# Four attentions of a decoder: a new order of work on every engine, and transfers dealt anew to two queues

## The edit

One table of 200 places for the three softmax kinds and the linear one becomes three tables of 50 places, one per kind, with a list of places for each of the eight score matmuls, exponentials, maxima and masks. GpSimd's and SyncE's operations get places too; before, they stood in a fixed order. The transfers are dealt anew: in c0 and c1 the keys go from GpSimd's queue to SyncE's and one copy of the high queries from SyncE's to GpSimd's; in a0 the keys go to SyncE's; in a1 two copies of the high queries and the keys for the maxima go to GpSimd's, and one key part and the values to SyncE's. In a1 one PSUM bank is shared otherwise (`maxT`). Every arithmetic operation stays on its engine, and their number and sizes stay the same.

```diff
+SLOTS = 50
+
+PLACES = {
+    "linear": {
+        "pe": {"xnT": 0, "y0": 151, "scoresT": [68, 70, 74, 102, 104, 108, 111, 114], "values": [103, 106, 109, 112, 116, 117, 119, 123],
+                "outT1": 155, "qk": 7, "attT1": 160, "y1": 163, "outT0": 115, "v": 21, "attT0": 122},
+        "act": {"high": 0, "take1": 101, "lnT": -48, "features": -47, "rstd": -96, "take0": 55},
+        "dve": {"exp": [63, 65, 66, 68, 100, 103, 107, 108], "out1": 151, "stats": -48, "attT1": 154, "features": 5, "y1": 156, "norm": -41,
+                "out0": 110, "low": 11, "v": 12, "attT0": 114, "y0": 117},
+        "sp": {"high1": 0, "high0": -49, "keys": -48},
+        "pool": {"bias": 50, "low": 1, "values": 52},
+        "banks": [[('xnT', 0), ('k', 0)], [('q', 0), ('v', 0)]],
+    },
+    "cross": {
+        "pe": {"y1": 200, "scores": [51, 54, 58, 61, 64, 68, 71, 75], "scoresT": [113, 116, 119, 122, 126, 128, 132, 152], "xnT": 3,
+                "values": [120, 124, 127, 130, 155, 159, 162, 165], "outT0": 156, "qk": 7, "attT0": 160, "y0": 167, "outT1": 173,
+                "attT1": 179, "maxT": 81, "v": 33},
+        "act": {"exp": [108, 110, 111, 112, 113, 150, 153, 156], "maxT": 101, "take0": 152, "rstd": -46, "lnT": 5, "high": 7, "take1": 159},
+        "dve": {"max": [50, 52, 54, 56, 58, 60, 61, 63], "v": 51, "out0": 153, "attT0": 155, "low": 7, "y0": 159, "out1": 162, "norm": -36,
+                "attT1": 165, "stats": -84, "y1": 167},
+        "sp": {"keys": 50, "max_q": 1, "max_k": 2, "maxima": 53, "ctx": -96},
+        "pool": {"low": 0, "high1": 1, "values": 2, "bias": -47, "high0": 4},
+        "banks": [[('q', 0), ('v', 0)], [('xnT', 0), ('k', 0), ('maxT', 1)]],
+    },
+    "scrambled": {
+        "pe": {"maxT": 100, "scores": [51, 54, 58, 63, 67, 70, 73, 75], "scoresT": [121, 124, 126, 130, 132, 152, 156, 159],
+                "values": [129, 131, 134, 153, 161, 165, 168, 172], "xnT": 5, "outT1": 207, "qk": 10, "attT1": 212, "y1": 214, "v": 16,
+                "outT0": 169, "attT0": 177, "vback": 78, "y0": 183},
+        "act": {"maxT": 100, "exp": [109, 111, 112, 114, 151, 152, 156, 158], "lnT": 3, "take0": 154, "high": 5, "rstd": -43, "take1": 160,
+                "group_q": 13},
+        "dve": {"max": [50, 52, 54, 58, 60, 63, 65, 66], "y0": 201, "out1": 203, "group_v": 55, "attT1": 206, "low": 7, "y1": 209,
+                "norm": -39, "v": 12, "out0": 164, "attT0": 167, "spread": 68, "vback": 69, "group_k": 70, "stats": -79},
+        "sp": {"key_part0": 50, "maxima": 101, "max_q": 2, "key_part2": 3, "values": 4},
+        "pool": {"key_part1": 0, "bias": 51, "high1": 2, "max_k": -47, "high0": 4, "low": 5},
+        "banks": [[('xnT', 0), ('k', 0), ('vback', 1)], [('maxT', 2), ('q', 0), ('v', 0)]],
+    },
+}
...
-        SLOTS = 200
-
-        if cross:
-            AT = {"pe_scores": 207, "pe_scoresT": 465, "pe_xnT": 22, "pe_outT0": 629, "pe_values": [510, 530, 550, 570, 610, 630, 650, 670], 
-                "pe_attT0": 646, "pe_y0": 651, "pe_qk": 43, "pe_outT1": 712, "pe_v": 100, "pe_attT1": 764, "pe_y1": 801, "pe_maxT": 388, 
-                "act_exp": 460, "act_high": 23, "act_take1": 661, "act_rstd": -176, "act_take0": 565, "act_maxT": 362, "act_lnT": -14, 
-                "dve_max": 200, "dve_out0": 609, "dve_attT0": 627, "dve_y0": 664, "dve_low": 48, "dve_out1": 706, "dve_attT1": 742, 
-                "dve_stats": -219, "dve_v": 185, "dve_norm": -30, "dve_y1": 783}
-        else:
-            AT = {"pe_scores": 200, "pe_scoresT": 441, "pe_xnT": 2, "pe_outT0": 583, "pe_values": [484, 504, 524, 544, 584, 604, 624, 644], 
-                "pe_attT0": 625, "pe_y0": 646, "pe_qk": 67, "pe_outT1": 688, "pe_v": 109, "pe_attT1": 730, "pe_y1": 751, "pe_vback": 372, 
-                "pe_maxT": 373, "act_lnT": 0, "act_exp": 441, "act_features": 62, "act_high": 63, "act_take1": 664, "act_rstd": -75, 
-                "act_take0": 566, "act_maxT": 367, "act_group": 188, "dve_max": 200, "dve_mask": 441, "dve_out0": 602, "dve_attT0": 623, 
-                "dve_y0": 664, "dve_features": 65, "dve_low": 66, "dve_out1": 707, "dve_attT1": 728, "dve_stats": -90, "dve_v": 131, 
-                "dve_group_v": 332, "dve_norm": -47, "dve_group_k": 354, "dve_vback": 395, "dve_y1": 776}
-        if linear:
-            AT.update({"act_high": 83, "dve_low": 109})
...
+        def old_stacks_used(eng, s):
+            need(eng, scoresT_mm, s.back(1).count(8, 0))
+            pass_waits(eng)
+
...
+        def place_stacks(eng, at, t, slot):
+
+            if "ctx" in at and (s := due(t, slot, at["ctx"])):
+                load_ctx(eng, s)
...
                 def step(t):
-                    if cross:
-                        if live(t.back(2)):
-                            place_maxima(t.back(2))
-                        if live(t.back(1)):
-                            place_q(t.back(1))
-                        if live(t):
-                            place_for_maxima(t)
-                        if live(t.back(-1)):
-                            load_ctx(t.back(-1))
-                    elif scrambled:
-                        if live(t.back(2)):
-                            place_maxima(t.back(2))
-                        if live(t.back(1)):
-                            place_q(t.back(1))
-                        if live(t):
-                            place_for_maxima(t)
-                    else:
-                        if live(t.back(1)):
-                            place_q(t.back(1))
+                    for slot in range(SLOTS):
+                        place_stacks(sp, SP_AT, t, slot)
 
...
                 def step(t):
-                    if cross:
-                        if live(t.back(1)):
-                            place_keys(t.back(1))
-                        if live(t):
-                            place_high_queries(t)
-                        if live(t):
-                            add_bias(t)
-                        if live(t):
-                            extend_values(t)
-                        if live(t):
-                            place_low_queries(t)
-                    elif live(t):
-                        add_bias(t)
-                        place_keys(t)
-                        if scrambled:
-                            place_values(t)
-                        place_low_queries(t)
-                        if linear:
-                            extend_values(t)
+                    for slot in range(SLOTS):
+                        place_stacks(pool, POOL_AT, t, slot)
+                        if s := due(t, slot, POOL_AT["bias"]):
+                            add_bias(s)
+                        if not scrambled and (s := due(t, slot, POOL_AT["values"])):
+                            extend_values(s)
 
...
                 def scores_transposed(C, n):
                     b, g = divmod(n, 4)
                     if n == 0:
-                        pe.wait_ge(stack_high[C.ring], C.half(16 * n_sp, 1))
-                        pe.wait_ge(stack_low[C.ring], C.half(16 * n_pool, 1))
+                        wait_landed(pe, "stack", C, 1)
...
```

More of the change, by code:

```diff
@@ L148, in attention_phase, with wait_landed @@
         qhi_ready, qlo_ready, khi_ready, klo_ready = sem("qhi_ready"), sem("qlo_ready"), sem("khi_ready"), sem("klo_ready")
-        stack_high, stack_low = sem2("stack_high"), sem2("stack_low")
+        transfers = {"stack": {"high0": 4, "high1": 4, "low": 4, "keys": 3}, "max": {"max_q": 1, "max_k": 4},
+                     "key_parts": {"key_part0": 4, "key_part1": 4, "key_part2": 4}}
+        if scrambled:
+            transfers["max"] = {"max_k": 4}
+        per_queue = {use: {queue.engine: sum(n for name, n in sizes.items() if name in at) for queue, at in ((nc.sync, SP_AT), (nc.gpsimd, POOL_AT))}
+                     for use, sizes in transfers.items()}
+        landed = {use: {queue: sem2(f"{use}_{n}") for n, (queue, count) in enumerate(counts.items()) if count} for use, counts in per_queue.items()}
+        def wait_landed(eng, use, s, uses):
+            for queue, sems in landed[use].items():
+                need(eng, sems[s.ring], s.half(16 * per_queue[use][queue], uses))
         scoresT_mm, probs_ready, values_mm = sem("scoresT_mm"), sem("probs_ready"), sem("values_mm")
@@ new lines, in place_maxima @@
+        def place_maxima(eng, s):
+            eng.wait_ge(maxT_ready, s.count(1, 1))
+            pass_waits(eng)
+            old_stacks_used(eng, s)
+            if scrambled:
+                for j in range(4):
+                    eng.dma_start(raw_words(q_blocks[s.ring][96:97, j, :]), raw_words(negmaxT[:, s.ring, 32 * G * j:32 * G * (j + 1)])).then_inc(shift_in[s.ring], 16)
+            else:
+                eng.dma_start(raw_words(q_blocks[s.ring][96:97, :, :]), raw_words(negmaxT[:, s.ring, :])).then_inc(shift_in[s.ring], 16)
@@ new lines, in place_high_queries, with place_low_queries @@
+        def place_high_queries(eng, s, rep):
+            old_stacks_used(eng, s)
```

(124 more changed lines are left out.)

160 lines of the change are left out of this document (40 added, 120 removed).

## The computation

```python
x = x + _L0_attn_ref(_layernorm(x), ...)              # a0: linear, causal mask, no softmax
x = x + _L0_xattn_ref(_layernorm(x), ctx, ctx, ...)   # c0: softmax over 120 keys
x = x + _L0_ffn_ref(_layernorm(x), ...)               # f0: experts
x = x + _L1_attn_ref(_layernorm(x), ...)              # a1: heads by a plain reshape, rope, softmax over 128 keys
x = x + _L1_xattn_ref(_layernorm(x), ctx, ctx, w, ..) # c1: as c0, with log(abundance) added to the scores
x = x + _L1_ffn_ref(_layernorm(x), ...)               # f1: experts
# a0:  phi = elu + 1;  A = tril(phi_q @ phi_k.T);  y = (A @ v) / (A.sum(-1) + eps);  y @ Wp.T + bp
# c0, a1, c1:  p = softmax(q @ k.T * scale);  o = p @ v;  o @ wo.T + bo
```

## Where the time went without the edit

| | before |
|---|---|
| median of three runs | 3421.53 us (3418.21 to 3422.27) |
| the profiled execution's own time | 3419.62 us |
| its span in the trace | 3417.9 us |
| TensorE busy | 2878.8 us, 84% |
| VectorE busy | 2199.5 us, 64% |
| ScalarE busy | 1723.4 us, 50% |
| GpSimd busy | 1115.2 us, 33% |
| mean granted TensorE clock | 0.891 |

### Its profile

The page is one execution under the profiler, slowest core; times in us unless marked ns, Lnnn a source line. Parts: engine busy times, 40 slices in busy tenths (PEclk is TensorE's granted clock), DMA queues, the critical chain, the costliest instruction groups (busy, mean ns, idle before and its releaser), DMA issues. The chain is left out here.

```text
span 3417.9 us, 71787 instructions
## 1 busy us (share of the span) xinstructions
PE 2878.8 (84%) x21120; PEld 1678.6 (49%) x21120; DVE 2199.5 (64%) x5591; ACT 1723.4 (50%) x3446; POOL 1115.2 (33%) x1890
## 2 busy tenths in 40 slices
PE   4777777999769999999568788786999969999997
PEld 2444444555422222222134444443555548888886
DVE  4666676887566666666455555653778756666764
ACT  2222224666458888888534444443666633333332
POOL 4333334666410000000165555552666610000000
PEclk9888888999879999999778877876999989999999
DMA  4333333333256555566254454542333310000001
GB/s 91 54 48 54 47 56 78 99 105 96 72 112 117 117 114 115 115 120 123 58 68 62 63 61 59 62 60 45 100 100 100 101 52 1 0 0 0 0 0 50
DMA packets 238119, 237.15 MB, mean 69 GB/s; under 512 B 158285, under 2 KB 204879, under 8 KB 233651
## 3 DMA queue, kind: packets, MB, share of 16 engines
q1 hardware_dynamic: 187315, 161.35, 24.5%
q0 software_dynamic: 50688, 74.36, 11.5%
HBM read 84.65 MB, written 8.39 MB: 27 GB/s over the span
## 5 line engine op out<-in xcount | busy, mean ns | idle before, releaser
L1094 ACT ACTIVATE f_act_out<-f_hid 128x512 f32<-128x512 f32 x1024 | 528.9, 613 | 129.0 <-PE f_hid L1272 128.0
L505 ACT ACTIVATE c_probs<-c_bank 120x512 f32<-120x512 f32 x512 | 303.5, 596 | 143.4 <-PE c_bank L849 134.4
L668 DVE TENSOR_REDUCE c_negmax<-c_bank 128x4 f32<-128x480 f32 x512 | 333.9, 654 | 57.3 <-PE c_bank L836 53.0
L1478 ACT ACTIVATE f_silu<-f_bank 128x512 f32<-128x512 f32 x256 | 151.6, 598 | 350.8 <-PE f_bank L1605 350.7
L668 DVE TENSOR_REDUCE a_negmax<-a_bank 128x4 f32<-128x512 f32 x256 | 175.4, 686 | 226.4 <-PE a_bank L836 222.7
L1148 DVE SCALAR_TENSOR_TENSOR f_prod<-f_exp,f_b,f_spread 128x512 f32<-128x512 f32 x256 | 188.9, 750 | 201.0 <-PE f_exp L1280 186.0
L861 PE MATMUL a_bank<-a_probs,a_v_ext 128*32 128x128 f32 x4096 | 258.2, 342 | 64.8 <-ACT a_outT L446 52.3
L1280 PE MATMUL f_exp<-f_act_out,f_w 128*32 128x512 f32 x2048 | 291.5, 643 | 0.7 <-DVE f_prod L1148 0.6
L849 PE MATMUL a_bank<-stacks_q_blocks,stacks_k_stack 96*128 96x512 f32 (+1 forms) x512 | 271.7, 533 | 22.9 <-issue 9.3
L1272 PE MATMUL f_hid<-f_h_stack,f_w 50*128 50x512 f32 x1024 | 241.1, 503 | 55.2 <-ACT f_act_out L1094 54.7
L505 ACT ACTIVATE a_probs<-a_bank 128x512 f32<-128x512 f32 x256 | 154.0, 601 | 242.2 <-PE a_bank L849 241.0
(11 more groups left out here) (230 smaller groups left out, 5874.5 us busy)
## 6 DMA issues: line engine op xcount, KB each, us to landing
f_spread<-f_scratch SPq DMA_DIRECT2D x256, 256.0 KB, 8.3
stacks_k_stack<-c_k_parts POOLq DMA_DIRECT2D x192, 120.0 KB, 3.2
stacks_q_blocks<-a_q_parts SPq DMA_DIRECT2D x512, 32.0 KB
stacks_q_blocks<-c_q_parts POOLq DMA_DIRECT2D x512, 32.0 KB, 2.5
stacks_k_stack<-a_k_parts POOLq DMA_DIRECT2D x96, 128.0 KB, 4.2
f_h_stack<-f_h_parts SPq DMA_DIRECT2D x96, 128.0 KB, 14.0
stacks_q_blocks<-a_q_parts POOLq DMA_DIRECT2D x256, 32.0 KB, 4.5
stacks_q_hi<-c_q_parts SPq DMA_DIRECT2D x64, 128.0 KB
```

The source lines that it names most:

```text
L505: act.activation(probs[:keys, n, :], scoreT_ps[n % 2][:keys, :], ACT.Exp, scale=scale).then_inc(probs_ready, 1)
L668: dve.tensor_reduce(out=negmax[:, B.ring, :].rearrange("p (j q) -> p j q", j=4)[:, :, g * G + b], in_=score_ps[n % 2][:, 0:4 * keys].rearr ...
L1094: act.activation(act_out[:, k % 16, :], hid_ps[:, k % HID_BANKS, :], ACT.Gelu).then_inc(act_ready, 1)
```

## Timing with the edit

Change in run time: -4.7%.

| | before | changed |
|---|---|---|
| median | 3421.90 us | 3262.72 us (3256.24 to 3264.80, 4 runs) |
| ratio | | 0.9532, 95% interval 0.9515 to 0.9549 |
| span of the profiled execution | 3417.9 us | 3259.3 us |
| mean granted clock | 0.891 | 0.918 |

Each attention ends with additions of the projected result to x, 64 of them. The view of that one source line gives, for each kernel, when the first and the last of them began; before first, then changed (engine, operation, names, count, shortest/median/longest ns, first and last start in us, shapes).

A forecast was written before the change was run, and what follows sets the result against it. The prediction took waits in engine order to hold back a0 and a1, with c0 and c1 nearly filled by TensorE. It summed 3421 - 96 - 128 - 5 = 3192, say 3195 us, range 3090 to 3330 us.

The forecast's parts named there:

- a0: a step of 15.0 us brought to 12.0, which saves 96 us: In a0, the linear attention: spreading the output path over the step cuts it from 15.0 to 12.0 us, saving 96 us.
- The waits of the output path: In a0: TensorE idles 68 us of 300, nearly all there: 26.9 attended values, 17.1 addition to x, 24.1 mostly output copy.
- VectorE as the next bound: In a0 after the change: VectorE should bound, with 58.47 of 85 us busy, or 10.3 us per step.
- a1: a step of 19.5 us brought to 15.5, which saves 128 us: In a1, heads by a plain reshape: the step falls from 19.5 to 15.5 us, saving 128 us.
- TensorE's work shrinks as it fills: In a1: TensorE's 15.7 us per step at clock 0.74 should shrink as it fills and the clock rises.
- The count of GpSimd's issues: In a1: GpSimd goes from 16 to 20 transfers a step, at 0.65 us each, needing some 13.5 us.
- the wait for the keys of the maxima: In a1: TensorE's idle time is mostly this wait, 28.8 us, and these keys are now issued earlier.
- The crosses: "perhaps 5 us" less: In c0 and c1: TensorE is nearly full, 82.1 of 85 us in c1, so perhaps 5 us saved.
- The way to slower that was named: In a1: GpSimd waits 8.6 us beside 13.5 us work, step 22.1; a0 trades waits; 3505 us; 0.09 for slower overall.

## Review

### Why the prediction was right, and where it was not

The forecast was 3195 us, in a range of 3090 to 3330; 3262.72 us was measured. The sign and the place of the gain were right; of its three terms one was mis-sized (a1) and one had the wrong sign (c0 and c1, the crosses).

**The main cause.** The kernel became faster by 159 us because TensorE, ScalarE and VectorE run a0 (the linear attention) and a1 (heads by a plain reshape) in a new order, in which TensorE waits less; in a1 the order needs the new dealing of the transfers too. All stretches below are from the first to the last addition to x. In a0 the new order alone, with the transfers left as before, took the stretch from 462.3 to 327.7 us: ahead of the three groups of TensorE's output path, which had idled 68.1 us in 300, TensorE idled 8.9 in 230. In a1 the new order alone took 768.4 us, the new dealing alone 797.5, both together 519.2, against 607.0 before. The PSUM bank that a1 shares otherwise went with the order in every run, so its own part is not shown.

**a0: a step of 15.0 us brought to 12.0, which saves 96 us.** a0 ended 96.4 us earlier, at 11.6 us a step (14.7 before, by the additions). The waits of the output path did go, and VectorE as the next bound was right: with the new order alone a step took 10.4 us and VectorE was busy 216.37 of 230 us, near the 10.3 us of work that the forecast counted. That the sum fits so closely is luck: the order by itself saves 134.6 us, and the new dealing, which the forecast did not look at in a0, takes 37 of them back. With GpSimd's copy of the values moved ahead of the next step's low queries, a0 took 324.4 us, though the keys still went through SyncE's queue. So it was the copy's place in GpSimd's queue, not the path of the keys.

**a1: a step of 19.5 us brought to 15.5, which saves 128 us.** It saved 78: a step went from 19.3 to 16.5 us, and the first addition came 9.4 us later, a cost of the start that the forecast put at nothing. That TensorE's work shrinks as it fills came true: by its busy share it had an estimated 15.6 us of work a step before and 14.1 after, at a granted clock of 0.79 and 0.86, still short of the upper of its two levels (2.4 GHz, 1.00 in the rows). The count of GpSimd's issues was about right too (13.5 us a step forecast; 63.77 of 85 us, or 12.4 us a step, measured). The term that was mis-sized is the idle time that stays. The forecast read TensorE's idle time before as mostly the wait for the keys of the maxima; that was 28.8 of 76.8 us in 400, and 33.1 more stood in two waits for ScalarE and VectorE, which the new order removed (they stay with the new dealing alone). It did not count the waits that would be left or come anew: after the change TensorE still idles 52.8 us in 370, 2.4 us a step, where 15.5 us would have left 1.4. Of these, 23.9 us are for a copy of VectorE that stood behind values not yet landed, 11.7 for the keys of the maxima. Moving the values forward in SyncE's queue took VectorE's wait away (27.2 us in 370, then 1.2 in 350), and a1 came out 22 us longer, so that wait alone was not the bound.

**What in the dealing a1 needs.** Not that SyncE's queue be shorter: with 24 transfers a step in it, but without the high queries, a1 took 563.5 us; with 24, eight of them high queries ahead of the queries and keys for the maxima, 768.4. Merely moving the maxima's transfers ahead of the high queries left 751.1 us; VectorE then stood 249.5 us in 550 for a key part that had gone to the end of the queue. By these runs it is above all the high queries that have to leave SyncE's queue (one key part and the values changed queues with them, which was not taken apart); that the keys for the maxima leave too is worth another 44 us, from one execution each. Why the old order does not bear the new dealing is open. TensorE waits there for the row of maxima, which in one step was issued 3.6 us after it was made and reached the matmul 6.7 us after the end of its issue; moving it forward was not tried.

**The crosses: "perhaps 5 us" less.** They took 15.6 us more. The forecast looked at TensorE's fill and found little to gain, but not at what the new places could lose: SyncE issues the 120 KB keys of a stack ahead of the small transfers that the next scores wait for. With the small transfers first, the crosses took 341.0 and 340.0 us (357.3 and 364.5 changed, 352.3 and 353.3 before), and the whole kernel, with the copy of the values and the values of a1 moved too, 3201.66 us.

**The way to slower that was named**, GpSimd waiting in its order beside 13.5 us of issue in a1, a step of 22.1 us, is what the trace shows when the dealing stands alone: of a step of 25.3 us GpSimd worked 13.1 and waited 11.9 for the next step's keys for the maxima. With these issued in their own step a1 still took 749.9 us instead of 797.5, so that wait is not the whole of the loss. With both parts together GpSimd stood waiting 90.9 us in 370, or 4.0 us a step.

The Trainium skill, DMA: Bandwidth & Descriptors, section "Anatomy of one DMA — SWDGE (gpsimd) path", says that the transfer engines wait for no semaphore and that any such wait happens on the issuing sequencer before dispatch. The traces agree: with the new dealing in the old order SyncE stood 251.7 us in 600 of a1 waiting for ScalarE's queries, and issued nothing of what came behind in its queue meanwhile.

### What to carry to other kernels

A queue that issues transfers in order is an engine in the schedule: whatever waits in it holds all that stands behind, so put its work in the order in which the consumers need it, and a small copy behind a late transfer counts as late. When the order of the computation and the dealing of the transfers change together, time each stretch with each part alone: here the dealing gave back over a quarter of the order's gain in one stretch (37.2 of 134.6 us) and was indispensable in the next. A wait that the profile puts down to one engine can belong to another that ended just then; read the two timelines beside each other before acting on it.

### What the runs showed of the hardware

Issues add up: SyncE took 2.6 us for four of 32 KB, about 0.65 us each, so its 20 in a1 of the changed kernel fill some 13 of a step's 16.5 us. The Trainium skill, DMA: Bandwidth & Descriptors, section "Issuing engines are not separate DMA queues", says that starting transfers from several engines only saves time on the sequencer, "which is usually small relative to the DMA itself". Against the DMA itself the issue is small here too: in a1 of the changed kernel GpSimd's transfers of 32 KB took a median of 4.1 to 4.3 us from issue to landing. But landings overlap and issues of one queue do not, so that with transfers this small the issues take up most of the step.

Landing can lag far behind issue: with the new order and the old dealing, in one step of a1, SyncE's last issue ended at 1927.31 us, and its queue then still moved over 900 packets, for some 6 us.

The same keys make other packets on the two queues. In a0, with the keys on GpSimd (the new order with the old dealing), SyncE's 172 transfers of 32 KB made 6920 packets, 40 each; with the keys on SyncE (the changed kernel) 170 such and 63 of the keys made 15979, so some 145 a key transfer. On GpSimd, where 84 transfers of the queries made 2718 packets, 88 of these and 66 of the keys made 5984, so some 48 a key transfer. It cost a0 nothing that shows: 324.4 us with the keys on SyncE and the copy of the values in its better place, 327.7 with them on GpSimd.
